# First norm by halves, the first head's rope in four slots, and the later norms in pieces

### Which function is being tuned?

```
h = layernorm(x) * (1 + ca) + sa                  # x: [2, 1024, 128]
q, k, v = h @ w_aq, h @ w_ak, h @ w_av            # 8 heads of 128
q, k = rope(q), rope(k)      # cat(even*cos - odd*sin, even*sin + odd*cos)
p = softmax(q k^T / 128, causal)
x = x + ga * (p v) @ w_ao
h = layernorm(x) * (1 + cb) + sb
x = x + gb * (sum over top 2 of 8 experts of coef_e * down_e(silu(gate_e h) * up_e h)
              + shared_down(silu(shared_gate h) * shared_up h))
# sa, ca, ga, sb, cb, gb = silu(c) @ wmod; |ga|, |gb| held at 0.25 or more
```

### What was edited?

- START makes the first norm in two halves of four tiles (Z and the new step r for the power). The x loads are the first on SyncE's queue; c, the first two parts of w_mod and the first head's w_qk go to ScalarE's queue, and GpSimd issues the value weights only when the first x half has landed.
- The modulations are formed in two parts: shift and scale of the first norm in START, the rest in head 1 (K 6).
- Head 0's rope has four slots, two of them in idle parts of other tensors; its sums and lo parts run on VectorE instead of GpSimd. The lo part of the other heads' w_qk goes from VectorE to GpSimd.
- Value weights are split later, in stage 0 (W 3), in halves and in other banks, and only the scores of tile 4 wait for them.
- Stage 0 gets lists of its own for the four engines. The norm of batch 1 goes from stage 0 to heads 2 to 4, and the norm of index 2 is spread over one head more.

```diff
...
 }
 START = """
-M 0 0; M 0 1; Z 0; K 0; Y 0 0; W 0; Y 0 1; L 0 0; L 0 1; Q+ 0; Q+ 1; W 1; K 1; a+ 0; a+ 1; h+ 0; l+ 0; h+ 1; l+ 1
-Q+ 2; Q+ 3; W 2; a+ 2; h+ 2; v 2; v 3; a+ 3; h+ 3; l+ 2; l+ 3
+M 0 0; Z 0 0; r 0 0; M 0 1; Z 0 1; r 0 1; K 0; W 0; Y 0 0; Y 0 1; L 0 0; L 0 1; Q+ 0; Q+ 1; K 1; Q+ 2; W 2; a+ 0; a+ 1
+h+ 0; l+ 0; h+ 1; l+ 1; Q+ 3; W 1; K 5
 """
 PUT = {
-    0: {1: "Q+ 0", 3: "M 1 0; M 1 1; Z 1; Y 1 0; Y 1 1"},
-    H - 2: {6: "T 4 1; v 2; v 3; L 1 0; L 1 1"},
-    H - 1: {1: "T' 5 1; Q+ 0"},
-    H + 2: {0: "G 0 0; G 0 1", 1: "T' 5 1; F 0 0"},
-    H + 3: {1: "T' 5 1; F 0 1"},
-    H + 4: {1: "M 2 0", 4: "M 2 1"},
-    H + 5: {1: "Z 2", 4: "Y 2 0; Y 2 1"},
-    B * H - 2: {6: "T 4 1; v 2; v 3"},
-    B * H - 1: {0: "K 2", 2: "L 2 0; L 2 1", 4: "K 3", 5: "K 4"},
+    (0, 1, "PE"): "S 1; S 2; S 3; T 0 0; Q+ 0; T 1 0; S 4; Q+ 1; v 0; v 1",
+    (0, 1, "DVE"): "a 2; I 0; S 1; I 1; a 3; l 2; S 2; I 2; l 3; S 3; W 3; T 0 0; I 3; Q+ 0; T 1 0; S 4; I 4; Q+ 1; v 0; v 1",
+    (0, 1, "ACT"): "X 1; h 2; X 2; h 3; W 3; X 3; T 0 0; T 1 0; X 4; v 0; v 1",
+    (0, 1, "POOL"): "N 0; N 1; N 2; N 3; a+ 0; N 4; l+ 0",
+    (1, 0): "K 6",
+    (2, 1): "M 1 0", (2, 4): "M 1 1",
+    (3, 1): "Z 1", (3, 4): "r 1",
+    (4, 1): "Y 1 0", (4, 4): "Y 1 1",
+    (H - 2, 6): "T 4 1; v 2; v 3; L 1 0; L 1 1",
+    (H - 2, 6, "ACT"): "T 4 1; O' 1; v 2; v 3; L 1 0; L 1 1",
+    (H - 1, 1): "T' 5 1; Q+ 0",
+    (H + 2, 0): "G 0 0; G 0 1",
+    (H + 2, 1): "T' 5 1; F 0 0",
+    (H + 3, 1): "T' 5 1; F 0 1",
+    (H + 4, 1): "M 2 0", (H + 4, 4): "M 2 1",
+    (H + 5, 1): "Z 2", (H + 5, 4): "r 2",
+    (H + 6, 1): "Y 2 0", (H + 6, 4): "Y 2 1",
+    (B * H - 2, 6): "T 4 1; v 2; v 3",
+    (B * H - 1, 0): "K 2",
+    (B * H - 1, 2): "L 2 0; L 2 1",
+    (B * H - 1, 4): "K 3",
+    (B * H - 1, 5): "K 4",
 }
 LAST = """
 T' 4 1; I' 6; N' 6; I' 7; E 0; T' 5 0; N' 7; J 0 0; J 0 1; A' 0 0; T' 5 1; T' 6 0; T' 6 1; A' 0 1; T' 7 0; A' 0 2; A' 0 3
 T' 7 1; O' 0; J 0 2; U 0; J 0 3; A' 1 0; A' 1 1; A' 1 2; A' 1 3; A' 1 4; A' 1 5; A' 1 6; A' 1 7; J 0 4; G 1 0
-s 1; s 2; s 3; s 4; O' 1; G 1 1; F 1 0; U 1; H 0; F 1 1; M 3 0; M 3 1; C 1; Z 3
+s 1; s 2; s 3; s 4; O' 1; G 1 1; F 1 0; U 1; H 0; F 1 1; M 3 0; M 3 1; C 1; Z 3; r 3
 """
 BETWEEN = {3: "Y 3 0; Y 3 1", 4: "L 3 0; L 3 1", 5: "J 1 0; E 1; J 1 1; J 1 2", 9: "J 1 3; J 1 4"}
 RING_STEPS = "QVTLFECB"
...
-PLACED = set(steps(START, -1)) | set(steps(LAST, B * H))
-for stage, lines in PUT.items():
-    PLACED.update(step for text in lines.values() for step in steps(text, stage))
+def put(n, line, engine):
+    return PUT.get((n, line, engine), PUT.get((n, line), ""))
+
+
+@functools.cache
+def placed(engine):
+    out = set(steps(START, -1)) | set(steps(LAST, B * H))
+    for stage, line, *_ in PUT:
+        out.update(steps(put(stage, line, engine), stage))
+    return out
...
-            if i in PUT.get(n, {}):
-                yield from steps(PUT[n][i], n)
-            yield from (step for step in steps(line, n) if step not in PLACED)
+            yield from steps(put(n, i, engine), n)
+            yield from (step for step in steps(line, n) if step not in placed(engine))
     yield from steps(LAST, B * H)
...
-        st_mod = hT[:, 0:6 * M].rearrange("p (k d) -> p k d", d=M)
+        st_mod = attnT[:, 0, 0:6 * M].rearrange("p (k d) -> p k d", d=M)
...
+        turned_at = [turned[:, 0, :], turned[:, 1, :], headT[:, 0, :], hT[:, 0:BLOCK]]
+        sin_at = [sin_part[:, 0, :], sin_part[:, 1, :], headT[:, 1, :], hT[:, BLOCK:T]]
+        swapped_at = [swapped[:, 0, :], swapped[:, 1, :], attnT[:, 1, BLOCK:T],
+                      normed[:, 0:TPB, :].rearrange("p t m -> p (t m)")]
+
         def rope_chunk(n, c):
             g = CHUNKS * n + c
-            return g, g % SLOTS, g // SLOTS + 1
+            return g, g if g < CHUNKS else g % SLOTS
+
+        def slot_used(g):
+
+            return 1 + g // SLOTS - (1 if g >= CHUNKS else g // SLOTS)
...
+        def half_heads(a):
+            return slice(H // 2 * a, H // 2 * (a + 1))
+
+        def value_bank(a):
+
+            return ps[:, 1 + 2 * a, :].rearrange("p (h m) -> p h m", m=M)
+
+        def norm_tiles(k):
+
+            return slice(0, TILES) if k is None else tiles_of(k)
+
+        def norm_count(i, k):
+            return k + 1 if i == 0 else NBLK + i
...
-            sp.dma_start(c_sb[:], cT).then_inc(c_loaded, 16)
             for k in range(NBLK):
                 sp.dma_start(rows[:, 0, tiles_of(k), :],
                              x[0].rearrange("(k t p) m -> k p t m", p=P, t=TPB)[k]).then_inc(x_loaded[k], 16)
             sp.dma_start(ident[:], ident_in).then_inc(ident_loaded, 16)
-            sp.dma_start(st_qk[:, 0:1, :], w_qk[:, 0:1, :]).then_inc(qk_loaded, 16)
...
                 for to, of in ((0, HALF), (HALF, 0)):
-                    sp.dma_start(swapped[to:to + HALF, slot, :],
-                                 sin_part[of:of + HALF, slot, :]).then_inc(halves_swapped[slot], 16)
+                    sp.dma_start(swapped_at[slot][to:to + HALF, :],
+                                 sin_at[slot][of:of + HALF, :]).then_inc(halves_swapped[slot], 16)
...
+            pool.wait_ge(x_loaded[0], 16)
             pool.dma_start(st_vT, w_vT).then_inc(vo_loaded, 16)
             pool.dma_start(st_o, w_o).then_inc(vo_loaded, 16)
             pool.dma_start(router_sb[:], router).then_inc(router_loaded, 16)
...
+            def split_rest():
+                pool.wait_ge(wqk_hi_ready, 2)
+                pool.tensor_tensor(wqk[1][:, 1:H, :], st_qk[:, 1:H, :], wqk[0][:, 1:H, :].bitcast(F32),
+                                   ALU.subtract).then_inc(wqk_ready, 1)
+
+            def rstd_step(i, k=None):
+                some = norm_tiles(k)
+                if norm_count(i, k) == 1:
                     pool.wait_ge(pool_consts_ready, 1)
-                pool.wait_ge(vareps_ready, i + 1)
-                pool.tensor_tensor(rstd[:], vareps[:], minus_half[:], ALU.pow).then_inc(rstd_ready, 1)
+                pool.wait_ge(vareps_ready, norm_count(i, k))
+                pool.tensor_tensor(rstd[:, some], vareps[:, some], minus_half[:, some], ALU.pow).then_inc(rstd_ready, 1)
             def add_rope(n, c):
-                _, slot, used = rope_chunk(n, c)
-                pool.wait_ge(halves_swapped[slot], 32 * used)
-                pool.tensor_tensor(turned[:, slot, :], turned[:, slot, :], swapped[:, slot, :],
-                                   ALU.add).then_inc(rotated_ready, 1)
+                g, slot = rope_chunk(n, c)
+                pool.wait_ge(halves_swapped[slot], 32 * slot_used(g))
+                pool.tensor_tensor(turned_at[slot], turned_at[slot], swapped_at[slot], ALU.add).then_inc(rotated_ready, 1)
...
-                if name == "a":
+                if name == "a" and of[0]:
                     add_rope(*of)
-                elif name == "l":
+                elif name == "l" and of[0]:
...
+                elif step == ("W", 2):
+                    split_rest()
+                elif name == "r":
                     rstd_step(*of)
...
-            act.dma_start(st_mod, w_mod).then_inc(mod_loaded, 16)
+            act.dma_start(c_sb[:], cT).then_inc(c_loaded, 16)
+            act.dma_start(st_mod[:, 0:2, :], w_mod[:, 0:2, :]).then_inc(mod_first_loaded, 16)
+            act.dma_start(st_qk[:, 0:1, :], w_qk[:, 0:1, :]).then_inc(qk_loaded, 16)
+            act.dma_start(st_mod[:, 2:6, :], w_mod[:, 2:6, :]).then_inc(mod_loaded, 16)
...
-                act.copy(wvo[0][:], ps[:, 0:2, :].rearrange("p a (h m) -> p (a h) m", m=M)).then_inc(wvo_hi_ready, 1)
+                for a in (0, 1):
+                    act.copy(wvo[0][:, half_heads(a), :], value_bank(a)).then_inc(wvo_hi_ready, 1)
...
                 if (i, k) == (0, 0):
-                    act.wait_ge(mod_steps, 6)
+                    act.wait_ge(mod_steps, 2)
+                elif (i, k) == (B, 0):
+                    act.wait_ge(mod_steps, 8)
                 act.activation(hT[:, cols_of(k)], bank_of(unit), ACT.Identity,
...
-                g, slot, _ = rope_chunk(n, c)
-                act.wait_ge(rotated_ready, g + 1)
-                act.copy(qk_part(n, c, 0), turned[:, slot, :]).then_inc(qk_hi_ready, 1)
+                g, slot = rope_chunk(n, c)
+                if n == 0:
+                    act.wait_ge(first_rotated, c + 1)
+                else:
+                    act.wait_ge(rotated_ready, g - CHUNKS + 1)
+                act.copy(qk_part(n, c, 0), turned_at[slot]).then_inc(qk_hi_ready, 1)
...
+            def first_modulations():
+                dve.wait_ge(mod_filled, 1)
+                dve.tensor_copy(mod_all[:, 0:2, :],
+                                ps[:, OUT_BANK, 0:2 * B].rearrange("p (k b) -> p k b", b=B)).then_inc(mod_steps, 1)
+                dve.wait_ge(mod_steps, 1)
+                dve.tensor_scalar(mod_all[:, SCALE, :], mod_all[:, SCALE, :], 1.0, None, ALU.add).then_inc(mod_steps, 1)
+
             def modulations():
```

(169 more changed lines are left out.)

### What does the profiler show before the change?

The page is one execution under the profiler, slowest core; times in us unless marked ns, Lnnn a source line. Parts: engine busy times, 40 slices in busy tenths (PEclk is TensorE's granted clock), DMA queues, the critical chain, the costliest instruction groups (busy, mean ns, idle before and its releaser), DMA issues.

```text
span 476.4 us, 7658 instructions
## 1 busy us (share of the span) xinstructions
PE 432.7 (91%) x2608; PEld 366.0 (77%) x2608; DVE 374.5 (79%) x823; ACT 300.1 (63%) x654; POOL 312.0 (66%) x320
## 2 busy tenths in 40 slices
PE   2846799999999999899999999999799998879995
PEld 2634688888888898789888888888588877667883
DVE  3557888878888887788888878898978667698874
ACT  1362677777767586768677767767557685346542
POOL 3165677789888887598796888788958644430310
PEclk9977799999999999999999999999989999999999
DMA  8511122111211212022212121111112200000001
GB/s 281 160 44 46 45 46 66 45 45 45 45 45 45 55 46 57 22 62 47 51 45 64 30 63 45 46 45 44 45 44 47 89 17 1 0 1 11 14 22 45
DMA packets 16246, 24.03 MB, mean 50 GB/s; under 512 B 2512, under 2 KB 6992, under 8 KB 16208
## 3 DMA queue, kind: packets, MB, share of 16 engines
q1 hardware_dynamic: 15744, 22.10, 18.7%
q0 software_dynamic: 320, 1.05, 0.7%
q10 hardware_dynamic: 144, 0.39, 0.2%
HBM read 5.71 MB, written 1.05 MB: 14 GB/s over the span
## 4 chain that ended last, share of the span: by engine, by line
PE 75%; DVE 12%; POOL 5%; ACT 3%; issue 2%; DMA 2%; SPq 0%; DVEq 0%; POOLq 0%
PE ps L901 58%; PE ps L913 14%; DVE normed L713 2%; PE ps L980 2%; DMA rows<-in_x 1%; DVE neg_max L732 1%; POOL rstd L464 1%; DVE probs L827 1%; POOL probs L481 1%; DVE stats L694 1%; POOL turned L469 1%; POOL attnT L489 1%; DVE turned L727 1%; ACT hT L552 1%; PE ps L907 1%
## 5 line engine op out<-in xcount | busy, mean ns | idle before, releaser
L481 POOL TENSOR_SCALAR probs<-probs,inv_sum 128x128 f32<-128x128 f32 (+7 forms) x128 | 96.1, 752 | 65.8 <-DVE inv_sum L737 65.0
L569 ACT ACTIVATE probs<-ps,neg_max 128x128 f32<-128x128 f32 (+7 forms) x128 | 95.7, 748 | 56.1 <-DVE neg_max L732 55.9
L582 ACT CAST probsT_hi<-ps 128x512 fp32r<-128x512 f32 (+1 forms) x192 | 90.5, 481 | 42.9 <-PE ps L913 41.5
L732 DVE TENSOR_REDUCE neg_max<-ps 128x1 f32<-128x128 f32 (+7 forms) x128 | 95.8, 748 | 25.0 <-PE ps L980 24.9
L751 DVE TENSOR_TENSOR probsT_lo<-ps,probsT_hi 128x512 fp32r<-128x512 f32 (+1 forms) x192 | 102.7, 549 | 15.6 <-ACT probsT_hi L582 15.1
L913 PE MATMUL ps<-ident,probs 128*128 128x128 f32 x592 | 96.4, 277 | 8.3 <-DVE probsT_lo L751 5.2
L469 POOL TENSOR_TENSOR turned<-turned,swapped 128x512 f32<-128x512 f32 x64 | 82.7, 1293 | 21.3 <-DMA swapped<-sin_part 21.3
L913 PEld LDWEIGHTS ps<-ident,probs 128*128 128x128 f32 x592 | 71.0, 142 | 19.5 <-DVE probsT_lo L751 6.9
L901 PE MATMUL ps<-k_hi,q_hi 128*128 128x128 f32 (+2 forms) x192 | 75.4, 393 | 2.4 <-ACT probs L569 2.2
L901 PE MATMUL ps<-k_lo,q_hi 128*128 128x128 f32 (+2 forms) x192 | 66.7, 347 | 0.0
L901 PE MATMUL ps<-k_hi,q_lo 128*128 128x128 f32 (+2 forms) x192 | 66.4, 346 | 0.0
(11 more groups left out here) (133 smaller groups left out, 889.9 us busy)
## 6 DMA issues: line engine op xcount, KB each, us to landing
swapped<-sin_part SPq DMA_DIRECT2D x128, 128.0 KB, 2.3
out_dram<-rows SPq DMA_DIRECT2D x4, 256.0 KB, 2.3
probs<-in_w_qk SPq DMA_DIRECT2D x1, 896.0 KB, 11.0
tables<-in_w_gate_up SPq DMA_DIRECT2D x1, 640.0 KB, 4.0
rows<-in_x SPq DMA_DIRECT2D x2, 256.0 KB, 5.0
probs<-in_w_vT POOLq DMA_DIRECT2D x1, 512.0 KB, 6.6
probs<-in_w_o POOLq DMA_DIRECT2D x1, 512.0 KB, 7.4
tables<-in_cos_t SPq DMA_DIRECT2D x1, 512.0 KB, 8.3
```

The costliest lines, as they stand in the source:

```text
L481: pool.tensor_scalar(probs[:, t % 4, 0:w], probs[:, t % 4, 0:w], inv_sum[:, t:t + 1], 1.0, ALU.mult, ALU.mult).then_inc(probs_ready, 1)
L569: act.activation(probs[:, t % 4, 0:w], score_pair(t)[:, at:at + w], ACT.Exp, bias=neg_max[:, t:t + 1], accum_out=row_sum[:, t:t + 1]).then ...
L582: act.copy(probsT[t // TPB][0][:, j0:j0 + k, P * (t % TPB):P * (t % TPB + 1)], bank_of(unit)[:, 0:k * P].rearrange("p (j i) -> p j i", i=P ...
L732: dve.tensor_reduce(neg_max[:, t:t + 1], score_pair(t)[:, at:at + (t + 1) * P], AX.X, ALU.max, negate=True).then_inc(max_ready, 1)
```

### What were the times without the change?

| | us |
|---|---|
| time, median of 3 runs | 479.96 (477.79 to 480.32) |
| time of the profiled execution | 478.15 |
| its span | 476.4 |
| TensorE busy | 432.7 (91%) |
| VectorE busy | 374.5 (79%) |
| ScalarE busy | 300.1 (63%) |
| GpSimd busy | 312.0 (66%) |

### What was expected?

TensorE was taken to be busy from 60 us and starved before, so savings there should reach the end. 7.5 + 5 - 1 - 0.5 = 11 us, perhaps 1 from the clock: 480 - 12 = 468 us, range 461 to 475.

### Did it help?

New time over old: 0.9842, so faster.

| | before | after |
|---|---|---|
| time, median | 479.48 us (477.79 to 480.32) | 472.17 us (470.95 to 472.37) |
| ratio | | 0.9842, 95% interval 0.9805 to 0.988 |
| span of the profiled execution | 476.4 us | 470.5 us |

The account below looks back on a forecast made before the run.

Parts of the forecast that it names:

- the block: Second batch's norm: statistics, GpSimd power and normalising on the chain from 40.71 to 47.66 us, about 7 us; credited 5 us.
- VectorE's new work there: Same head as the second batch's norm: VectorE gets about 5 us of new sums and lo parts, losing about 1 us.
- the term for START and the first rope: Up to the first scores: first norm 3 us less, first scores at about 22 us instead of 29.46, 7.5 us in all.
- The engine: First rope: sums and lo parts on VectorE at some 0.7 us each, against 1.27 us for a GpSimd lo part.
- The halves of the first norm: First norm: halves no longer wait for each other, activations and first weights arrive earlier; estimated 3 us less.
- Losses of 0.5 us from norm pieces in dense heads: Later heads: moved norm pieces and the extra power on GpSimd may delay TensorE by about 0.5 us.
- A return of 1 us from a shorter fall: Granted clock: falls for less time, giving perhaps 1 us back.
- The way to the slower side: Head 0: VectorE's strict order delays maxima, dense regime starts where it did, norm pieces delay TensorE: 483 us; chance slower 0.03.

### Why was the prediction right in sign and range, and too high in gain?

The forecast was 468 us, 12 us faster, with a range of 461 to 475. Measured were 472.17 us, 7.3 us faster: right side, inside the range, and the gain forecast 1.6 times too large. Below, a head starts at VectorE's first row maximum for it.

**The main cause** is the norm of batch 1, which left head 0. It stood there as one block on VectorE and GpSimd (40.7 to 47.7 us), while TensorE ran dry. TensorE's first operation behind the block, in the kernel before, had waited 5.21 us:

```profile
48.70 0.90 PE L913 MATMUL ps<-ident,probs 128*128 128x128 f32 x3 [5.21 <-DVE probsT_lo L751]
```

With the block put back into the changed kernel it took 475.66 us, 0.9962 of the kernel before instead of 0.9842: 5.7 of some 7.5 us. In that kernel the block also holds up the second rope chunk of head 1, which it did not before, and this may be part of the 5.7. Moved alone in the kernel before, the norm made 474.72 us out of 479.2, a gain of 4.4 us. The forecast called the block 7 us of chain and credited 5, less 1 for VectorE's new work there. That was right as a mechanism and too small: with the block back head 1 began at 60.97 us instead of 53.43, 7.5 us later, and moving it alone shortened head 0 by 6.8 us (17.5 instead of 24.3 us). That it moved and that it was cut into pieces were not tried apart.

**The step that failed** is the term for START and the first rope: 7.5 us up to the first scores, all of it taken to the end. At head 1 nothing of it was left. With the norm block back in head 0 the changed kernel began head 1 1.7 us later than the kernel before, and the kernel before with that norm alone moved began it at 54.33 us, 0.9 us behind the changed one although its head 0 had started 1.9 us late for a late load of x. Four things were wrong in the term.
- Its size. The first projection came 3.5 us earlier (3 forecast), but the first scores at 25.06 us, not 22. VectorE sums were priced at 0.7 us each, but one took 3.70, because the change also gave GpSimd a 4.49 us subtraction at that moment. With it in seven pieces the four VectorE operations took about 1.2 us each and GpSimd 6.65 us. The sum ended at 23.54 us, just after GpSimd's operation at 22.99, and in a kernel with the sums on GpSimd, VectorE's products out of PSUM stayed at 0.68 us beside them. The Trainium skill's page "SBUF — State Buffer", section "SBUF: two separate sides", calls the pair of ports that GpSimd and VectorE share an exclusive lock that an instruction holds to its end; on VectorE it concerns operations in a two-port mode, and those with two SBUF inputs against a GpSimd operation that reads SBUF. The trace agrees with that, by the times just given.
- The milestone. Before, all four rope chunks of head 0 were well under way when its first maximum began. After, sums, lo parts and the split of the value weights stand behind the first maxima in VectorE's list. The first maximum was 8.9 us earlier, but VectorE's first rope product of head 1 only 0.2 us (35.00 instead of 35.18 us). An early first scores was mostly work put in another order.
- The rope of head 1. The forecast gave head 0 four slots and left the other heads with two and with GpSimd, and priced no wait for them. In the changed kernel the chain from 36.8 us to head 1 at 53.43 us runs through head 1's swaps by DMA (3.15 and 2.31 us), its sums and lo parts on GpSimd and its slots.
- The engine. Sums and lo parts on VectorE were to be the gain. Back on GpSimd, with the weights' split back on VectorE, head 1 came 2.3 us earlier (51.10 us) and the time was the same or better (0.9826 against 0.9842, intervals overlap).

The halves of the first norm gave at most 2.0 us at head 1: with all tiles at once again it began at 55.42 us, in a run in which VectorE also waited 2.6 us for the first head's weights. The forecast said that the halves no longer wait for each other, but in VectorE's list the statistics of the second half still come before the normalising of the first, and in the trace they did (5.55 and 7.85 us).

**Later costs and gains.** Losses of 0.5 us from norm pieces in dense heads were forecast; head 4 alone cost 1.9 us, in the changed kernel, in the kernel before with only this norm spread, and in the changed kernel with the first head's sums on GpSimd. Four normalising operations took 3.05 us instead of 1.11 beside GpSimd, and TensorE waited 1.7 us. Put right behind the first four, where GpSimd ran little, they were not stretched and TensorE waited 0.8 us.

On the other side, the forecast had nothing for the spread of the norm of index 2, and it is the second part of the gain. In the kernel before, its eight normalising operations took 4.58 us in one block on the chain:

```profile
340.69 4.58 DVE normed L713 x8
```

TensorE waited 3.5 us for it, as it did in the kernel before with only the batch 1 norm spread. In the changed kernel the longest such wait is 2.0 us. The starts of heads 13 and 15, around this norm, in the kernel before and in the changed kernel with the batch 1 norm put back:

```profile
326.85 0.28 DVE L732 TENSOR_REDUCE neg_max<-ps 128x1 f32<-128x128 f32 x1
...
377.61 0.27 DVE L732 TENSOR_REDUCE neg_max<-ps 128x1 f32<-128x128 f32 x1
```

```profile
327.88 0.28 DVE L812 TENSOR_REDUCE neg_max<-ps 128x1 f32<-128x128 f32 x1
...
375.29 0.27 DVE L812 TENSOR_REDUCE neg_max<-ps 128x1 f32<-128x128 f32 x1
```

That is 50.8 us with the block and 47.4 us with the spread, 3.4 us less, and 47.4 to 48.0 in the traces of all five variants of the changed kernel. So the 1.8 us that the changed kernel keeps with the batch 1 norm put back come from here and not from START: at head 5 it is 1.2 us behind the kernel before, at head 15 2.3 us ahead. In the changed kernel's own trace the two heads took 49.6 us, with a granted clock of 0.86 from 360 to 372 us where the five others show 1.00, and its lead grew by only 1.4 us from head 5 to head 15. This spread was not run by itself.

**The clock.** A return of 1 us from a shorter fall cannot be read off: the granted clock was 0.64 instead of 0.70 from 24 to 36 us and about as before from 36 to 48 (0.79, 0.78), and full from 48 us, where it had been 0.80 up to 60.

**The way to the slower side** that was named, that VectorE's strict list in head 0 holds the dense part back, did happen in part: up to the first rope product of head 1 it used up START's gain. It could not undo the norm's.

### What carries over to other kernels?

Ask of a block whether the bottleneck engine starves beside it: the norm of batch 1 cost 7.5 us as a block in the sparse head 0 and 1.9 us in pieces in heads 2 to 4, and in a dense head too TensorE waited 3.5 us for a norm that stood as one block. Count an earlier start only at a milestone behind which the same work remains, not at the first instruction that moved. And before work is moved between VectorE and GpSimd, look at what the other one runs at that time: in these traces a VectorE operation on two SBUF tensors was held while a GpSimd operation on SBUF ran, and the other way round, and the profile shows the wait as busy time.

### What did the runs show of the hardware?

- VectorE's sum of two SBUF tensors (128x512) took 0.69 us alone, 3.70 us beside a 4.49 us GpSimd subtraction, about 1.2 us beside pieces of it. Two GpSimd sums took 4.25 us instead of 2.6 beside a 2.03 us VectorE subtraction.
- Normalising from SBUF with one tensor input was hit too: 3.05 us for four operations instead of 1.11, and 4.58 instead of 2.13 for eight. The norm's statistics, also from SBUF, were not: eight took 1.64 us while GpSimd worked in SBUF, and four 0.87 us alone.
- GpSimd's power took 1.67 us for 8 columns and 1.07 for 4, so halving it did not halve its time.
- The second x half of the first batch was used from 7.66 us in one trace and from 10.09 us in another, with the same order of loads, and the first head's start moved by 1.9 us with it.
